# The matrix program of an attention unit in a new order, with the negated maxima by way of PSUM and one mask matmul for two diagonal blocks

### What does this kernel compute?

```python
def _L0_attn_ref(hidden_states, q_w, k_w, v_w, o_w, q_b, k_b, v_b, o_b):
    ...
    scores = jnp.einsum('bhqd,bhkd->bhqk', q, k) * scale
    scores = jnp.where(ki > qi, -jnp.inf, scores)
    attn = jax.nn.softmax(scores.astype(jnp.float32), axis=-1).astype(q.dtype)
    out = jnp.einsum('bhqk,bhkd->bhqd', attn, v)
    out = out.transpose(0, 2, 1, 3).reshape(b, s, HIDDEN)
    return out @ o_w.T + o_b

x = L0_attn_hidden_states
x = x + _layernorm(_L0_attn_ref(_layernorm(x, axis=-1), ...), axis=-1)
x = x + _layernorm(_L0_ffn_ref(_layernorm(x, axis=-1), ...), axis=-1)
```

### What does the change do?

The late values of the unit before now come ahead of the transposes of the maxima, and one projection step instead of two precedes both. The first passes are reordered, with the short tiles of one bank first, and are spread between the projection steps and the score rounds. VectorE writes the negated maxima to a PSUM bank of the ring first, copies them from there to SBUF, and takes the low part against the PSUM copy. In rounds with two diagonal blocks one matmul adds the mask onto both. ScalarE copies the accumulated values ahead of the rows of maxima and rounds the projection two rounds earlier.

```diff
+DIAGONALS = [sum(kt == t for kt, t, _ in pieces) for pieces in ROUNDS]
...
-MAXES = [(h, t, 1) for h in range(2) for t in range(TT // 2)] + [(h, t, 2) for h in range(2) for t in range(TT // 2, TT)]
+MAXES = [(0, 2, 1), (0, 3, 1), (1, 3, 1), (1, 2, 1), (1, 1, 1), (0, 0, 1), (0, 1, 1), (1, 0, 1),
+         (1, 4, 2), (0, 5, 2), (1, 5, 2), (1, 6, 2), (0, 4, 2), (0, 6, 2), (0, 7, 2), (1, 7, 2)]
...
-EARLY = TT
+NEEDS_REST = TT
+EARLY = 6
...
-            mask_k = sb(att, "mask_k", [P, P], BF16)
+            mask_k = sb(att, "mask_k", [P, 2, P], BF16)
...
             def body(g):
                 projected = g + 2 < ALL_UNITS
-                max_rows(g)
                 if g % UNITS:
                     copy_acc(g - 1)
+                max_rows(g)
                 if g + 3 < ALL_UNITS:
                     hi_of_qk(g + 3)
                 for r in range(NR):
                     exps(g, r)
-                    if r == 2 and projected:
+                    if r == 0 and projected:
                         hi_of_proj(g + 2, 0)
-                    if r == 6 and projected:
+                    if r == 4 and projected:
                         hi_of_proj(g + 2, 1)
...
             def negated(g):
 
-                vec.wait_ge(bank_free, use_of_rows(g))
+                use = use_of_rows(g)
+                vec.wait_ge(bank_free, use)
+                negative = ps[:, use % RING, 0:2 * TT].rearrange("p (t h) -> p t h", h=2)
                 m_hi, m_lo = m_spread[:, :, 0:HD + 1:HD].bitcast(F32R), m_spread[:, :, 1:HD + 2:HD].bitcast(F32R)
-                nc.vector.tensor_scalar(m_hi, m_full[:, :, :], -1.0, None, ALU.mult).then_inc(dve_unit, 1)
+                nc.vector.tensor_scalar(negative.bitcast(F32R), m_full[:, :, :], -1.0, None, ALU.mult).then_inc(dve_unit, 1)
                 vec.wait_ge(dve_unit, g + 1)
-                nc.vector.scalar_tensor_tensor(m_lo, m_full[:, :, :], -1.0, m_hi.bitcast(F32), ALU.mult, ALU.subtract).then_inc(m_ready, 1)
+                nc.vector.tensor_copy(m_hi, negative).then_inc(m_ready, 1)
+                nc.vector.scalar_tensor_tensor(m_lo, m_full[:, :, :], -1.0, negative, ALU.mult, ALU.subtract).then_inc(m_ready, 1)
...
                 if ahead:
                     maxima(g + 1, range(EARLY))
+                if projected:
+                    lo_of_proj(g + 2, 0)
                 if has_sums(g):
                     normalise(g - 1, None)
-                if projected:
-                    lo_of_proj(g + 2, 0)
                 if ahead:
-                    maxima(g + 1, range(EARLY, len(MAXES) - 3))
+                    maxima(g + 1, range(EARLY, len(MAXES) - 4))
                 if projected:
                     lo_of_proj(g + 2, 1)
                 if ahead:
-                    maxima(g + 1, range(len(MAXES) - 3, len(MAXES)))
+                    maxima(g + 1, range(len(MAXES) - 4, len(MAXES)))
...
             def transpose_maxima(g):
 
-                pe.wait_ge(m_ready, g + 1)
+                pe.wait_ge(m_ready, 2 * (g + 1))
...
-                    at_col = 0
+                    at_col, diagonals = 0, []
                     for kt, t, n in ROUNDS[r]:
-                        diagonal = kt == t
+                        if kt == t:
+                            diagonals.append(at_col)
                         last = nc.tensor.matmul(bank[:, at_col:at_col + n * P], k_stack[0:ROWS, s, h, kt * P:(kt + 1) * P],
-                                                q_stack[0:ROWS, s, h, t * P:(t + n) * P], start=True, stop=not diagonal)
-                        if diagonal:
-                            last = nc.tensor.matmul(bank[:, at_col:at_col + P], ident_bf[:, :], mask_k[:, :], start=False, stop=True)
+                                                q_stack[0:ROWS, s, h, t * P:(t + n) * P], start=at_col == 0, stop=not DIAGONALS[r])
                         at_col += n * P
+                    if len(diagonals) == 1:
+                        last = nc.tensor.matmul(bank[:, diagonals[0]:diagonals[0] + P], ident_bf[:, :], mask_k[:, 0], start=False, stop=True)
+                    elif diagonals:
+                        first, apart = (ST_BANK + h) * CH + diagonals[0], diagonals[1] - diagonals[0]
+                        blocks = ps_cols[:, first:first + 2 * apart].rearrange("p (a n) -> p a n", n=apart)[:, :, 0:P]
+                        last = nc.tensor.matmul(blocks, ident_bf[:, :], mask_k[:, :, :], start=False, stop=True)
                     last.then_inc(score_full, 1)
...
-                project_next(0, 0, 1)
-                transpose_maxima(g)
+                project_next(0, 0)
                 if has_sums(g):
                     values(g - 1, LATE_VALUES)
+                transpose_maxima(g)
+                project_next(0, 1)
+                maxima_of_next(0)
+                project_next(0, 2)
+                maxima_of_next(1)
+                pe.wait_ge(m_rows0, g + 1)
+                maxima_of_next(2)
                 scores(g, 0)
-                project_next(0, 2)
-                maxima_of_next(0, 1, 2, 3)
+                maxima_of_next(3)
+                project_next(0, 3)
+                maxima_of_next(4, 5)
                 scores(g, 1)
-                maxima_of_next(4, 5, 6, 7)
                 if has_sums(g):
                     total(g - 1)
-                project_next(0, 3)
+                maxima_of_next(6)
                 scores(g, 2)
+                project_next(1, 0, 1)
+                maxima_of_next(7)
+                scores(g, 3)
+                project_next(1, 2)
                 maxima_of_next(8)
-                scores(g, 3)
+                scores(g, 4)
                 maxima_of_next(9)
-                project_next(1, 0)
-                scores(g, 4)
+                project_next(1, 3)
                 maxima_of_next(10)
-                project_next(1, 1)
+                scores(g, 5)
+                maxima_of_next(11)
                 values(g, EARLY_VALUES)
-                scores(g, 5)
-                maxima_of_next(11, 12)
                 scores(g, 6)
-                project_next(1, 2, 3)
+                maxima_of_next(12, 13)
                 scores(g, 7)
-                maxima_of_next(13, 14)
+                maxima_of_next(14)
                 scores(g, 8)
                 maxima_of_next(15)
```

More of the change, by code:

```diff
@@ L80 @@
 NADD = 10
-MAXES = [(h, t, 1) for h in range(2) for t in range(TT // 2)] + [(h, t, 2) for h in range(2) for t in range(TT // 2, TT)]
+MAXES = [(0, 2, 1), (0, 3, 1), (1, 3, 1), (1, 2, 1), (1, 1, 1), (0, 0, 1), (0, 1, 1), (1, 0, 1),
+         (1, 4, 2), (0, 5, 2), (1, 5, 2), (1, 6, 2), (0, 4, 2), (0, 6, 2), (0, 7, 2), (1, 7, 2)]
+assert sorted(m[:2] for m in MAXES) == [(h, t) for h in range(2) for t in range(TT)]
 M_STEP = 48
@@ L530, in _ @@
             nc.gpsimd.memset(mask_q[:, :], 0.0).then_inc(pool_hi, 1)
-            nc.gpsimd.memset(mask_k[:, :], 0.0).then_inc(pool_hi, 1)
+            nc.gpsimd.memset(mask_k[:, :, :], 0.0).then_inc(pool_hi, 1)
             nc.gpsimd.memset(ones[:, :], 1.0).then_inc(pool_hi, 1)
@@ L539, in _ @@
                                     base=0, pattern=[[-1, P]], channel_multiplier=1).then_inc(pool_hi, 1)
-            nc.gpsimd.affine_select(out=mask_k[:, :], in_=mask_k[:, :], compare_op=ALU.is_ge, fill=MASKED,
-                                    base=0, pattern=[[1, P]], channel_multiplier=-1).then_inc(pool_hi, 1)
+            nc.gpsimd.affine_select(out=mask_k[:, :, :], in_=mask_k[:, :, :], compare_op=ALU.is_ge, fill=MASKED,
+                                    base=0, pattern=[[0, 2], [1, P]], channel_multiplier=-1).then_inc(pool_hi, 1)
             pool.wait_ge(pool_hi, 8)
@@ L1137, in first_pass @@
                 s = g % 2
-                if n in (0, EARLY):
-                    pe.wait_ge(q_loaded[s][0 if n == 0 else 1], DMA * STACK_DMAS * (g // 2 + 1))
-                    pe.wait_ge(k_loaded[s][0 if n == 0 else 1], DMA * STACK_DMAS * (g // 2 + 1))
+                if n in (0, NEEDS_REST):
+                    pe.wait_ge(q_loaded[s][n // NEEDS_REST], DMA * STACK_DMAS * (g // 2 + 1))
+                    pe.wait_ge(k_loaded[s][n // NEEDS_REST], DMA * STACK_DMAS * (g // 2 + 1))
                 h, t, banks = MAXES[n]
```

### Where does the old version spend its time?

How to read it: one execution, slowest core, us unless ns; L and a number is a source line. 1 busy time by engine, 2 the same in 40 slices (tenths; PEclk the granted TensorE clock), 3 DMA queues, 4 the chain that set the end, 5 groups by cost and what they waited for, 6 DMA issues and landing times.

```text
span 1197.8 us, 16659 instructions
## 1 busy us (share of the span) xinstructions
PE 1084.0 (91%) x5888; PEld 815.4 (68%) x5888; DVE 699.0 (58%) x1200; ACT 402.8 (34%) x651; POOL 616.6 (51%) x348
## 2 busy tenths in 40 slices
PE   4889999999898899998787999989999899989996
PEld 3756565556586565565465888878888788878885
DVE  6765666766577666666258444564455545473544
ACT  3224444444314444444423222232222322232221
POOL 5006666677623666667854544534554455435541
PEclk9988999999999999998788999999999999999998
DMA  6322222222321222221032332243223322242231
GB/s 209 90 57 67 62 62 63 63 62 62 115 71 40 63 63 62 62 55 39 36 123 88 105 105 96 89 150 105 92 92 121 134 89 95 105 148 90 95 116 41
DMA packets 52506, 104.34 MB, mean 87 GB/s; under 512 B 10848, under 2 KB 10848, under 8 KB 52192
## 3 DMA queue, kind: packets, MB, share of 16 engines
q1 hardware_dynamic: 52448, 103.59, 27.8%
HBM read 70.00 MB, written 8.39 MB: 65 GB/s over the span
## 4 chain that ended last, share of the span: by engine, by line
PE 66%; DVE 23%; issue 4%; ACT 3%; POOL 2%; DMA 1%; SPq 1%; DVEq 0%; ACTq 0%; POOLq 0%
PE ps L1091 17%; PE ps L1092 17%; PE ps L1093 17%; PE ps L1202 7%; DVE ps L893 7%; PE ps L1174 4%; PE ps L1147 2%; PE ps L1158 2%; DVE x_in L900 2%; DVE st_lo L876 1%; DVE m_full L893 1%; DVE attn L928 1%; ACT st_hi L667 1%; POOL p_sum L581 1%; DVE h_lo L971 1%
## 5 line engine op out<-in xcount | busy, mean ns | idle before, releaser
L597 POOL TENSOR_TENSOR gu_lo<-gu_raw,gu_hi 128x1024 fp32r<-128x1024 f32 x64 | 154.3, 2410 | 275.0 <-ACT gu_hi L779 275.0
L893 DVE CUSTOM_DVE_ANT_0 ps<-ps,mask_q 128x128 f32<-128x128 f32 (+7 forms) x256 | 187.7, 783 | 110.1 <-PE ps L1147 110.1
L1091 PE MATMUL ps<-xt_hi,gu_hi 128*128 128x512 f32 x512 | 200.6, 392 | 0.0
L1092 PE MATMUL ps<-xt_lo,gu_hi 128*128 128x512 f32 x512 | 200.2, 391 | 0.0
L1093 PE MATMUL ps<-xt_hi,gu_lo 128*128 128x512 f32 x512 | 199.9, 391 | 0.0
L965 DVE TENSOR_TENSOR h<-ps,silu 128x512 f32<-128x512 f32 x64 | 44.2, 690 | 246.9 <-PE ps L1093 246.9
L971 DVE TENSOR_TENSOR h_lo<-h,h_hi 128x512 fp32r<-128x512 f32 x64 | 159.9, 2499 | 2.2
L1174 PE MATMUL ps<-q_stack,k_stack 98*128 98x512 f32 (+3 forms) x384 | 133.1, 415 | 5.2 <-DVE q_stack L909 1.5
L1147 PE MATMUL ps<-k_stack,q_stack 96*128 96x512 f32 (+3 forms) x384 | 106.2, 379 | 12.5 <-DVE attn L928 7.8
L1091 PE MATMUL ps<-dn_hi,h_hi 128*128 128x512 f32 x256 | 102.9, 402 | 14.9 <-DVE h_lo L971 11.6
L779 ACT ACTIVATE gu_hi<-gu_raw 128x1024 fp32r<-128x1024 f32 x64 | 67.9, 1061 | 139.3 <-PE ps L1093 113.4
(11 more groups left out here) (118 smaller groups left out, 1881.9 us busy)
## 6 DMA issues: line engine op xcount, KB each, us to landing
gu_raw<-gu_w SPq DMA_DIRECT2D x64, 512.0 KB, 3.5
dn_raw<-dn_w SPq DMA_DIRECT2D x64, 256.0 KB, 2.7
x_in<-x SPq DMA_DIRECT2D x32, 256.0 KB, 4.6
q_stack<-st_hi SPq DMA_DIRECT2D x128, 64.0 KB, 2.0
k_stack<-st_hi SPq DMA_DIRECT2D x128, 64.0 KB, 2.0
qk_raw<-qk_w SPq DMA_DIRECT2D x16, 256.0 KB, 3.0
q_stack<-st_lo SPq DMA_DIRECT2D x64, 64.0 KB, 2.0
k_stack<-st_lo SPq DMA_DIRECT2D x64, 64.0 KB, 2.0
```

Of the source, the lines that this page charges most:

```text
L597: nc.gpsimd.tensor_tensor(gu_lo[:, s], gu_raw[:, s], gu_hi[:, s].bitcast(F32), ALU.subtract).then_inc(gu_split, 1)
L893: nc.vector.tensor_tensor_reduce(out=scores, in0=scores, in1=mask_q[:, SEQ - (t + 1) * P:], scale=1.0, scalar=MASKED, op0=ALU.add, op1=ALU ...
L1091: nc.tensor.matmul(dst, hi, r_hi, start=start, stop=False)
L1092: nc.tensor.matmul(dst, hi, r_lo, start=False, stop=False)
```

### What were the times without the change?

| What | Value |
|---|---|
| Median of 3 runs | 1200.42 us (1195.88 to 1200.49) |
| Profiled execution, its own time | 1199.58 us |
| Span in the trace | 1197.8 us |
| TensorE busy in the span | 1084.0 us, 91% |
| VectorE, ScalarE, GpSimd busy | 699.0, 402.8, 616.6 us |
| From 75 to 325 us: TensorE, VectorE busy | 223.97, 157.80 of 250 us |
| Second write of the negated maxima, first and last start | 82.6 and 573.1 us |
| First write of the negated maxima (VectorE, 128x16) | 172 ns at least, 1486 ns median |

### Did it help?

Change in run time: -7.4%.

The changed kernel took 1109.76 us (1108.25 to 1111.18, 4 runs) beside 1199.34 us: ratio 0.9256, 95% interval 0.9228 to 0.9284, a saving of 90 us where 28 had been forecast.

A forecast was written before the change was run, and what follows sets the result against it. The prediction took TensorE to bound the attention part (busy 223.97 of 250 us). It summed 28 + 5 + 4 = 37 us at most, gave back 9 us, and reached 1200.4 - 28 = 1172 us, range 1158 to 1188.

The forecast's parts named there:

- The wait before the transposes: TensorE standing before the eight transposes of the maxima once per unit: nearly all 28.1 us in 15 waits should go.
- the slow negation: VectorE's first negation, 1.79 us in the unit shown, read as held up by GpSimd; through PSUM about 0.2 us per step.
- The two measures for it: Negation through PSUM and late values ahead of the transposes (cover grows about 1.4 us): together exceed the 1.9 us average wait.
- perhaps 4 of the 12.3 us waited ahead of first passes: TensorE's waits ahead of first passes: the interleaved projections should recover perhaps 4 of 12.3 us.
- 9 us given back to new waits for banks and exponentials: With less slack, TensorE waits more for VectorE to free ring banks and for exponentials between score rounds: 9 us lost.
- The masks: Diagonal blocks of score rounds: merging masks saves one load and one issue, 0.05 us on 96 pairs, 5 us.
- The way to a slower end: New order lets banks run out; a new 2.5 us wait per unit (40 us) gives about 1210 us; slower 0.04.

### Why was the prediction wrong: the order of the matmuls was worth 51 us, and it had been put at a loss?

**The main cause.** The changed kernel took 1109.76 us instead of 1199.34, and the largest part comes from the order of TensorE's matmuls within a unit. With the negation, the late values and the merged masks of the change, but the old order of first passes and projection steps, the kernel took 1160.61 us; the new order brought the other 51 us. (The new order alone, on the kernel before, was not run: 51 us is its worth beside the other parts.) In seven units of the first batch it saved 27.7 us (186.7 to 159.0): 8.5 us of idle time, at most 6.8 us of clock, and some 12 us in which TensorE counted as busy with as many matmuls, that is, in waits too short to show as idle. The weight loads, which overlap the matmuls before them, waited in these units 27.0 us for other engines in the old order, in pieces of 0.9 us at most, and 5.4 us in the new one. 11.1 us of the 27.0 were first passes waiting for VectorE to free PSUM banks of the ring (none in the new order), the rest mainly score rounds waiting for ScalarE and projection steps waiting for VectorE.

Within the order, the place of the projection matmuls in the second half of a unit decides, as long as the first half is new: with the second half alone in the old order the changed kernel took 1169.31 us. There TensorE issued two first passes close behind the sums and stood up to 2.3 us per unit for a PSUM bank of the ring, which VectorE's normalisation keeps (30.1 us in 13 waits, 0.5 us in the changed kernel), and behind each of these waits its clock fell from 1.00 to 0.50 of full speed for some three microseconds (20.5 us of clock missing over twelve units). The change puts three projection steps, which write to a bank outside the ring, into this time. With the projection steps at their new places but the early values back at the old one the kernel took 1124.07 us; the values moved alone, with the projection steps at the old places, gave 1163.60 us. The new second half beside the old first one was not run.

**The wait before the transposes: right.** The prediction took nearly all of the 28.1 us that TensorE stood before the transposes of the maxima as removable; 1.3 us remained. It read the slow negation (1486 ns median for 16 columns) as held by GpSimd, because one of them ended just as GpSimd's add did. So did 14 of the 16, each 0.04 us behind the end of an add; the other two, with no add beside them, took 172 and 183 ns. Written to PSUM, the same instruction took 178 ns at most in the kernel with this part alone, beside adds that still ran. The Trainium skill's page "SBUF — State Buffer", section "Who interferes with whom", has VectorE and GpSimd share a pair of SBUF ports that one instruction holds to its end, and lists tensor_scalar among those that can use it; the trace agrees, with 1.79 us into SBUF beside an add against 0.18 us into PSUM.

**The two measures for it: right that each would do much, and they do not add up.** Negation alone gave 1170.23 us, late values alone 1170.55 us, about 27 us each; both with the merged masks gave 37 us. They remove one and the same wait.

**The clock: missing from the sum.** The prediction priced a wait at its idle time. But the granted clock was 0.93 in the seven units from 82.6 to 288.6 us before and 1.00 in the same units after, 13.65 us of clock in 206 us. That idle time costs clock was shown by filling it: with seven matmuls without use in each wait and VectorE as slow as before, the kernel got 10 us faster (1187.72 us), with 8.5 instead of 20.3 us of clock missing over twelve units. A stretch's granted clock stands in the same line of the trace as its busy time, and was read past. The Trainium skill's page "TensorE: Matmul & The Clock Gate", section "HAM oscillation — how this bites in real kernels", tells of a kernel whose waits for DMAs, about 3 to 5 us each by its figure, bring the clock down over and over. The traces agree in kind, and here shorter waits did it: in the kernel with the second half in the old order a stretch at 0.50 stands behind each wait of 2.3 us.

**The order: wrong in sign.** The step that failed is "perhaps 4 of the 12.3 us waited ahead of first passes", followed by 9 us given back to new waits for banks and exponentials: together a loss of 5 us, measured as a gain of 51. Idle time was read as the ceiling of what an order can bring. The idle time in front of the wide first passes fell by 8.5 us, twice the forecast, and that is still the small part. The rest lay in the clock and in waits too short to show as idle: under the whole change, TensorE's busy time in seven units fell by 27.9 us, 13.65 of them clock. Of the 14 us left the masks account for about 4 (with one mask per block put back the same seven units took 162.8 us instead of 159.0); the other 10 are, by elimination, short waits. And the 9 us of new waits did not come: TensorE's waits for maxima went from 2.1 to 2.7 us and those of the score rounds for exponentials from 2.3 to 3.0 us. What grew most is the wait of the sums for GpSimd's adds (9.2 us instead of 5.1). VectorE waited less for first passes (107.6 us before, 35.0 after, from 80 to 580 us).

**The masks: right in kind, too small.** A merged mask was put at 0.05 us, 5 us in all. With one mask per block put back the kernel took 1118.70 us, so it is 9 us, 0.09 us for each of 96.

**The way to a slower end** (short passes taken singly, long ones bunched, banks running out, 2.5 us per unit) describes the kernel with the old second half well: 2.3 us per unit, for a bank of the ring. It was seen as a danger of the new order and was one of the mixed order. The new first half with the old second half is 9 us slower than both halves old.

### What carries over to other kernels?

Price a wait of TensorE at its idle time and at the clock that it costs afterwards, and read the granted clock of the stretch before summing. Where several engines pass banks round in one fixed order, look for the step that keeps banks longest (here the normalisation) and put matmuls that need none of these banks behind its start: here that was worth 45 to 54 us, and the new first half of the unit without the new second half cost 9 us. A busy share of 90% does not bound the gain, since busy bars hold a lower clock and short waits too.

### What did the runs show of the hardware that was not expected?

Matmuls whose result nobody reads made a kernel 0.9% faster (0.9885 to 0.994), because they kept TensorE busy in a wait, and the clock stood at 1.2 instead of 2.4 GHz for less of the time (8.5 us of clock missing over twelve units instead of 20.3). Waits of 2.3 us were each followed by a stretch at 1.2 GHz, twelve of twelve. And a negation of 16 columns took 172 to 1871 ns into SBUF and 168 to 178 ns into PSUM.
